# Two transformer layers on one core: value product with stationary values, bias by copies into PSUM, first-stage evacuation split over two engines

### Which function is being tuned?

```python
x = x + xattn0(layernorm(x), ctx, ctx, ctx)   # A: (gelu(n @ ctx.T) * (n @ ctx.T)) @ ctx, per sequence
x = x + ffn0(layernorm(x))                    # B: bit_linear 128->512, depthwise conv over 3 rows + bias, silu, bit_linear 512->128
x = x + xattn1(layernorm(x), ctx, ctx, 16)    # C: 16 heads of 8, rope on q and k, alibi bias, softmax, @ v
x = x + ffn1(layernorm(x))                    # D: bit_linear 128->512, gelu, bit_linear 512->128

def bit_linear(x, w):
    # rows of x rounded to 8 bits by their largest absolute value, w rounded to -1, 0, 1 times a scale
    return act_quant(x) @ weight_quant(w).T
```

### What does the change do?

A: the product goes into a plain tile `hg` by one VectorE instruction, the last product works on halves of 64 rows, the context transposes go first in TensorE's group (so `cT` has two buffers), and ScalarE evacuates half of `nT`. B: the bias is no product any more; once, it is spread over 128 rows into `biasb`, and from the second group on it is copied into the PSUM bank (by ScalarE for even tiles, VectorE for odd ones) before the nine products add to it. The first rounding goes to GpSimd (`quant_v`); VectorE's group starts with the input maximum, and the rest of the input's rounding (`dequant_in`) follows the first hidden tile. C: the values become the stationary operand (32 columns), the exponentials move; the output comes out transposed, is copied to SBUF (`evac_o`), transposed back (`tr_o`), and multiplied by the inverse sums in one instruction. The value copies are four instead of two.

```diff
@@ VectorE, A
-                V.tensor_copy(nT[:, :, :], ps[:, 0, :].rearrange("p (t q) -> p t q", t=G)).then_inc(a_nT, 1)
+                V.tensor_copy(nT[:, 0:2, :], ps[:, 0, 0:2 * P].rearrange("p (t q) -> p t q", t=2)).then_inc(a_nT, 1)
...
-                    for b in range(2):
-                        r = slice(SEQ * b, SEQ * (b + 1))
-                        o = V.tensor_tensor(hbd[r, :, SEQ * b:SEQ * (b + 1)], ps[r, 2, 0:G * SEQ].rearrange("p (t q) -> p t q", t=G),
-                                            g1[r, :, :], ALU.mult)
-                    o.then_inc(a_h, 1)
+                    V.tensor_tensor(hg[:, :, :], ps[:, 2, 0:G * SEQ].rearrange("p (t q) -> p t q", t=G), g1[:, :, :], ALU.mult).then_inc(a_h, 1)
@@ VectorE, B
-                    for t in range(G):
-                        o = V.tensor_scalar(vq[:, t, :], n[:, p, t, :], qs[:, t:t + 1], MAGIC, ALU.mult, ALU.add)
-                    o.then_inc(w["q_chain"], 1)
-                    v.wait_ge(w["q_chain"], qc * i + 4)
+                def dequant_in(i):
+                    v.wait_ge(w["v_q"], i + 1)
+                    wait(v, w["front_tr"], i)
                     for t in range(G):
                         o = V.tensor_scalar(vq[:, t, :], vq[:, t, :], MAGIC, nabs[:, t:t + 1], ALU.subtract, ALU.mult)
...
+                def seed(i, t):
+                    V.tensor_copy(ps[:, HBANK[t], :], biasb[:, :]).then_inc(seed_v, 1)
...
                     if s not in PAIRED:
                         hid_scale(i, t, 1)
+                        if t % 2 and there(i + 1):
+                            seed(i, t)
...
-                    if there(i - 2):
+                    if s == "D" and there(i - 2):
                         add_out(i - 2, p)
                     if there(i + 1):
                         in_abs(i + 1, 1 - p)
                         scale_in(i + 1, 1 - p)
-                        quant_in(i + 1, 1 - p)
+                    if s == "B" and there(i - 2):
+                        add_out(i - 2, p)
                     if there(i):
                         hid(i, 0)
+                    if s == "B" and there(i + 1):
+                        dequant_in(i + 1)
@@ VectorE, C
+                def evac_o(T, t):
+                    v.wait_ge(c_av, T + 1)
+                    wait(v, c_otr, T - 1)
+                    V.tensor_copy(OT[:, t % 2, :, :].rearrange("p s q -> p (s q)"), ps[:, 6, 0:2 * P]).then_inc(c_OT, 1)
...
-                    for b in range(2):
-                        for hp in range(2):
-                            src = slice(SEQ * hp, SEQ * (hp + 1))
-                            o = V.tensor_tensor(
-                                O[SEQ * b:SEQ * (b + 1), p, t, :].rearrange("p (h w d) -> p h w d", w=2, d=HD)[:, :, hp, :],
-                                values_out(t)[src, :, b, HD * hp:HD * (hp + 1)],
-                                rden[src, t % 2, :, b:b + 1].broadcast_to([SEQ, HEADS // 2, HD]), ALU.mult)
-                    o.then_inc(c_o, 1)
+                    V.tensor_tensor(O[:, p, t, :].rearrange("p (q x d) -> p q x d", x=2, d=HD),
+                                    values_out()[:, :, 0:2 * HD].rearrange("p q (x d) -> p q x d", x=2),
+                                    rden[:, t % 2, :, :].unsqueeze(3).broadcast_to([P, PAIRS, 2, HD]), ALU.mult).then_inc(c_o, 1)
...
+                        if there(i - 1):
+                            evac_o(T - 4, t)
                         if there(gn):
                             evac_k(T + 1, t1)
@@ GpSimd, B
+                def quant_v(i, p):
+                    g.wait_ge(w["in_scale"], i + 1)
+                    POOL.tensor_tensor(spare2[:, :], qs[:, 0:1], qs[:, 0:1], ALU.mult)
+                    for t in range(G):
+                        o = POOL.tensor_scalar(vq[:, t, :], n[:, p, t, :], qs[:, t:t + 1], MAGIC, ALU.mult, ALU.add)
+                    o.then_inc(w["v_q"], 1)
...
                         if s == "B":
-                            low(i + 1)
+                            quant_v(i + 1, 1 - p)
...
                     if there(i):
                         quant(i, 0, p)
+                    if s == "B" and there(i + 1):
+                        low(i + 1)
@@ ScalarE
+                if there(i + 1):
+                    a.wait_ge(a_ctr, i + 2)
+                    S.copy(cT[:, 1 - p, :, :], ps[:, 1, :].rearrange("p (t q) -> p t q", t=G)).then_inc(a_cT, 1)
                 if there(i):
                     a.wait_ge(a_x1, i + 1)
...
                 if there(i + 1):
-                    a.wait_ge(a_ctr, i + 2)
-                    S.copy(cT[:, :, :], ps[:, 1, :].rearrange("p (t q) -> p t q", t=G)).then_inc(a_cT, 1)
+                    a.wait_ge(a_ntr, i + 2)
+                    S.copy(nT[:, 2:4, :], ps[:, 4, 0:2 * P].rearrange("p (t q) -> p t q", t=2)).then_inc(a_nT2, 1)
...
+                def seed(T, t):
+                    a.wait_ge(w["hid_act"], T + 1)
+                    S.copy(ps[:, HBANK[t], :], biasb[:, :]).then_inc(seed_a, 1)
...
                             back(T - lag, (t - lag) % 2)
+                        if s == "B" and t % 2 == 0 and there(i) and there(i + 1):
+                            seed(T, t)
@@ TensorE, before B
+                for t in range(G):
+                    o = T_.matmul(ps[:, HBANK[t], :], ones33[:, :], bias33[:, :], start=True, stop=True)
+                o.then_inc(bias_mm, 1)
@@ TensorE, A
-                        o = T_.matmul(ps[:, 3, t * D:(t + 1) * D], hbd[:, t, :], ctxb[:, (c - 1) % CBUF, t, :], start=True, stop=True)
+                        for b in range(2):
+                            r = slice(SEQ * b, SEQ * (b + 1))
+                            o = T_.matmul(ps[r, 3, t * D:(t + 1) * D], hg[r, t, :], ctxb[r, (c - 1) % CBUF, t, :], start=True, stop=True)
@@ TensorE, B
+                        wait(t_, seed_v if t % 2 else seed_a, 2 * (i - 1) + t // 2 + 1)
...
-                                T_.matmul(hid, vT[:, p, tap, vh, 2 * t:2 * t + 2, :].rearrange("p b q -> p (b q)"), convT[:, wh, tap, :],
-                                          start=first_mm, stop=False)
-                                first_mm = False
-                        T_.matmul(hid, ones33[:, :], bias33[:, :], start=False, stop=True).then_inc(w["hid"], 1)
+                                o = T_.matmul(hid, vT[:, p, tap, vh, 2 * t:2 * t + 2, :].rearrange("p b q -> p (b q)"), convT[:, wh, tap, :],
+                                              start=False, stop=(tap, wh) == (2, 1), skip_group_check=True)
+                        o.then_inc(w["hid"], 1)
@@ TensorE, C
-                    wait(t_, c_o, T - 1)
-                    for q in range(HEADS // 2):
-                        at = ((q % 2) * 4 + q // 2) * P
-                        o = T_.matmul(ps[:, 6 + k, q * VW:q * VW + AVN], pT[:, k, at:at + P], vx[:, p, t, q * VW:q * VW + AVN],
-                                      start=True, stop=True)
+                    wait(t_, c_OT, T)
+                    for half in range(2):
+                        for b in range(2):
+                            for u in range(4):
+                                q = 4 * half + u
+                                at = ((q % 2) * 4 + q // 2) * P + b * SEQ
+                                w = (b * PAIRS + q) * VW
+                                o = T_.matmul(ps[VROWS * u:VROWS * (u + 1), 6, half * P + b * SEQ:half * P + (b + 1) * SEQ],
+                                              vx[:, p, t, w:w + VROWS], pT[:, k, at:at + SEQ], start=True, stop=True)
                     o.then_inc(c_av, 1)
+                def tr_o(T, k):
+                    t_.wait_ge(c_OT, T + 1)
+                    wait(t_, c_o, T)
+                    for half in range(2):
+                        o = T_.transpose(ps[:, 7, half * P:(half + 1) * P], OT[:, k, half, :], ident)
+                    o.then_inc(c_otr, 1)
...
                             s2(T - 2, t % 2, ts)
+                        if there(i - 1):
+                            tr_o(T - 4, t % 2)
```

More of the change, by code:

```diff
@@ L30 @@
 SLOT = 32
-VW = 2 * (2 * HD + 1)
-AVN = 96
+PAIRS = HEADS // 2
+VW = 2 * HD + 2
+VROWS = 32
 EPS = 1e-5
@@ L129, in program @@
         bias33 = sb("bias33", [33, HID], F16)
+        biasb = sb("biasb", [P, HID])
         wk = sb("wk", [P, 2, 3, CH, D], F16)
@@ L145, in program @@
         nT = sb("nT", [P, G, P])
-        cT = sb("cT", [P, G, P])
+        cT = sb("cT", [P, 2, G, P])
         g1 = sb("g1", [P, G, SEQ])
-        hbd = sb("hbd", [P, G, P])
+        hg = sb("hg", [P, G, SEQ])
         nabs = sb("nabs", [P, G])
@@ L170, in program @@
         kp = sb("kp", [P, 2, G, HEADS, SLOT], F16)
-        vx = sb("vx", [P, 2, G, HEADS // 2 * VW + AVN - VW])
+        vx = sb("vx", [P, 2, G, 2 * PAIRS * VW + VROWS - VW])
         qqT = sb("qqT", [P, 2, 2, 4, P], F16)
@@ L175, in program @@
         pT = sb("pT", [P, 2, 2 * HID])
-        rden = sb("rden", [P, 2, HEADS // 2, 2])
+        OT = sb("OT", [P, 2, 2, P])
+        rden = sb("rden", [P, 2, PAIRS, 2])
```

(109 more changed lines are left out.)

### Where does the old version spend its time?

How to read it: one execution, slowest core, us unless ns; L and a number is a source line. 1 busy time by engine, 2 the same in 40 slices (tenths; PEclk the granted TensorE clock), 3 DMA queues, 4 the chain that set the end, 5 groups by cost and what they waited for, 6 DMA issues and landing times.

```text
span 698.7 us, 21093 instructions
## 1 busy us (share of the span) xinstructions
PE 576.8 (83%) x7334; PEld 406.1 (58%) x7334; DVE 571.7 (82%) x2027; ACT 505.7 (72%) x844; POOL 425.9 (61%) x682
## 2 busy tenths in 40 slices
PE   2567749999999999759989799999999948776675
PEld 2456624444444444338878688888888835444443
DVE  4789966787878785586999879999999668989984
ACT  3347667777777877567978678888887558889884
POOL 5222234545454543796878858888876048888874
PEclk9779969999999999957999989999999875558656
DMA  9912120000000000000100000000000000111111
GB/s 260 287 47 63 44 61 1 2 1 1 0 0 2 0 2 0 1 16 18 33 18 18 19 18 18 18 17 18 4 3 3 2 1 16 46 31 30 35 43 46
DMA packets 33178, 21.75 MB, mean 31 GB/s; under 512 B 1729, under 2 KB 30913, under 8 KB 33090
## 3 DMA queue, kind: packets, MB, share of 16 engines
q1 hardware_dynamic: 31216, 19.50, 9.6%
q10 hardware_dynamic: 1874, 1.06, 0.5%
HBM read 16.36 MB, written 4.19 MB: 29 GB/s over the span
## 4 chain that ended last, share of the span: by engine, by line
PE 40%; DVE 30%; issue 12%; POOL 7%; ACT 6%; DMA 3%; SPq 1%; DVEq 1%; ACTq 0%; POOLq 0%
PE ps L937 17%; DVE qp L494 7%; DVE kbd L486 6%; PE ps L1043 5%; PE ps L960 5%; DVE O L509 4%; DVE stats L347 4%; PE ps L951 3%; PE ps L940 3%; DMA X<-in_x 3%; ACT hqT L749 2%; PE ps L985 2%; POOL hq L585 2%; PE ps L923 2%; POOL vhl L576 2%
## 5 line engine op out<-in xcount | busy, mean ns | idle before, releaser
L937 PE MATMUL ps<-convT,vT 128*128 128x512 f16 x576 | 137.5, 384 | 1.2 <-ACT vT L732 1.2
L1043 PE MATMUL ps<-vx,pT 128*128 128x96 f32 x1024 | 134.5, 287 | 0.0
L703 ACT ACTIVATE n<-X,nbias,rstd 128x128 f32<-128x128 f32 (+1 forms) x256 | 105.1, 483 | 33.7 <-POOL nbias L554 33.3
L1043 PEld LDWEIGHTS ps<-vx,pT 128*128 128x128 f32 x1024 | 123.9, 198 | 2.6
L434 DVE TENSOR_REDUCE habs<-h 128x1 f32<-128x512 f32 x128 | 85.5, 680 | 47.7 <-ACT h L743 37.9
L552 POOL TENSOR_TENSOR rstd<-veps,mhalf 128x4 f32<-128x4 f32 x64 | 64.7, 1011 | 70.7 <-DVE veps L363 61.8
L806 ACT COPY qqT<-ps 128x1024 f16<-128x1024 f16 (+1 forms) x66 | 65.0, 985 | 43.5 <-PE ps L985 42.4
L585 POOL TENSOR_SCALAR hq<-h,hs 128x512 f16<-128x512 f32 x128 | 88.6, 693 | 10.1
L749 ACT ACTIVATE hqT<-ps 128x512 f16<-128x512 f16 x128 | 76.0, 594 | 21.5 <-PE ps L951 19.2
L937 PEld LDWEIGHTS ps<-convT,vT 128*128 128x128 f16 x576 | 52.9, 99 | 57.9 <-ACT vT L732 5.2
L960 PE MATMUL ps<-wT,hqT 128*128 128x128 f16 x512 | 61.1, 254 | 22.8 <-ACT hqT L749 22.6
(11 more groups left out here) (105 smaller groups left out, 1159.1 us busy)
## 6 DMA issues: line engine op xcount, KB each, us to landing
ctxb<-in_ctx SPq DMA_DIRECT2D x32, 256.0 KB, 3.0
out<-X SPq DMA_DIRECT2D x16, 256.0 KB, 2.3
wall<-in_L_ffn_w ACTq DMA_DIRECT2D x4, 256.0 KB
qp<-in_operand_pads SPq DMA_DIRECT2D x8, 128.0 KB, 4.2
kp<-in_operand_pads SPq DMA_DIRECT2D x8, 128.0 KB, 3.1
X<-in_x SPq DMA_DIRECT2D x1, 512.0 KB, 5.4
tables<-in_rope_tables SPq DMA_DIRECT2D x1, 321.0 KB, 5.9
pad<-in_operand_pads SPq DMA_DIRECT2D x1, 288.0 KB, 17.0
```

What stands on the lines that cost most here:

```text
L703: o = S.activation(n[:, p, t, :], xt_(i, t), ACT.Identity, bias=nbias[:, p, t:t + 1], scale=rstd[:, p, t:t + 1])
L937: T_.matmul(hid, vT[:, p, tap, vh, 2 * t:2 * t + 2, :].rearrange("p b q -> p (b q)"), convT[:, wh, tap, :], start=first_mm, stop=False)
L1043: o = T_.matmul(ps[:, 6 + k, q * VW:q * VW + AVN], pT[:, k, at:at + P], vx[:, p, t, q * VW:q * VW + AVN], start=True, stop=True)
```

### How fast was the old version?

| what | us |
|---|---|
| median of 3 runs (lowest to highest) | 698.91 (696.68 to 699.06) |
| profiled execution, its own time | 700.49 |
| span of the profiled execution | 698.7 |
| busy over the span: TensorE, VectorE, ScalarE, GpSimd | 576.8, 571.7, 505.7, 425.9 |
| stage A, 30 to 70 us: TensorE, VectorE, ScalarE, GpSimd busy; granted clock | 28.50, 37.24, 22.12, 9.99 of 40; 0.81 |
| stage D, 590 to 640 us: the same | 38.12, 45.68, 42.89, 41.37 of 50; 0.58 |
| first convolution product of B starts, last one starts | 100.7, 289.8 |
| chain of work that ended last: TensorE, VectorE, issue, GpSimd, ScalarE | 40%, 30%, 12%, 7%, 6% |

### Faster or slower?

The kernel now needs 6.3% less time.

The kernel after takes 653.4 us (median of 4, 652.01 to 656.23) against 697.79 us for the kernel before beside it: ratio 0.937, interval 0.9329 to 0.9412. The profiled execution took 656.23 us, its span is 654.4 us.

A forecast was written before the change was run, and what follows sets the result against it. Bounds taken: TensorE in the convolution stage, VectorE in the attention and first stages (then ScalarE in the first). Savings of 12.5 + 7 + 13 = 32.5 us, less a microsecond for building bias copies, gave 668 us, range 650 to 686.

The forecast's parts named there:

- the attention stage: Attention: one normalising product plus a copy replace four products on VectorE, 0.2 us less a tile, 13 us over 64 tiles.
- the convolution stage: Convolution: dropping the bias product shortens TensorE's group, 0.8 us a group after waits, 15 groups, 12 to 13 us.
- the untouched last stage: Last stage of the kernel: not touched by the change, so no gain or loss was counted.
- four of 0.222 us against 0.29 and 0.42: Attention, VectorE: four normalising products of 0.222 us become one of about 0.29 plus a copy of about 0.42.
- only gives it slack: Attention: TensorE's work falls from 2.0 to an estimated 1.5 us a tile, which was said to give it only slack.
- where 1.5 were forecast: Attention, TensorE: 16 records a tile (2.0 us) become narrow products and two transposes, estimated at 1.5 us.
- the 0.32 forecast from the start of the bias product: Convolution: the bias product holds TensorE from 215.14 to 215.46, so 0.32 us a tile would go.
- the 0.8 that was counted: Convolution: gain per group of four tiles, 0.8 us of the 1.3 saved on TensorE, the rest eaten by waits.
- The first stage: First stage: VectorE loses 0.75 of 3.7 us; 0.5 us gained for each of 14 groups, 7 us before bias copies.
- ScalarE become the limit: First stage: ScalarE takes half of a 0.69 us copy, stands near 3.0 us a group and becomes the limit.
- The rival: Attention: TensorE gets half clock over a third of tiles, about 2 us lost each, kernel near 710 us; slower: chance 0.06.

### Why the total was right and its terms were not

The forecast was 668 us (650 to 686), the kernel took 653.4, 3.4 us inside the lower end. The direction was right; that the time fell into a range 36 us wide owes something to luck. In the profiles the attention stage gave 34 us where 13 were forecast, the convolution stage 6 where 12.5 were, and the untouched last stage took 2.5 us more.

**The main cause.** In the attention stage, four normalising products a tile became one product and one copy on VectorE, which before had no gap in its full stretches. With the attention part of the change alone the kernel took 664.8 us, 35 less than before. The forecast took the lengths of the records: four of 0.222 us against 0.29 and 0.42, so 0.2 us a tile and 13 us in all. That step failed. What counts on a full engine is the distance from one start to the next: the four products held VectorE for 0.96 us, product and copy hold it for 0.57, because the next instruction starts 0.06 to 0.08 us before the record of these two ends, and the four of before did not overlap at all (0.236 us from start to start). That is 0.39 us in the tile without layer norm work (3.16 to 2.76 us), and 64 times it is 25 us. The rest came in the tiles with layer norm work, 4.90 to 4.16 us in the longest, part of it in a four-column step that waits for GpSimd (the last section), 1.15 us before and 0.97 after. Four tiles in a row went from 15.48 to 13.28 us (341.52 to 354.80), and 16 times 2.2 us is 35, about what the stage gained. With the product cut into four pieces again and all else of the change kept, the stage went from 218 back to 253 us and the kernel to 687.1 us. These pieces, cut so that each reads and writes the same half of the rows, came 0.18 us apart with records of 0.218; what kept the four of before from overlapping was not tried.

**The second half of it, which the forecast dismissed.** The forecast said that TensorE's shorter value product "only gives it slack". It is needed. Before, one tile was 3.46 us of TensorE work without a wait, beside a mean of 3.87 us on VectorE; the two were near level. With two products of 64x128 in place of the four in the kernel before, 0.33 us a tile less on VectorE and TensorE as it was, the kernel took 682.1 us beside 700.1: 18 us, after which TensorE was busy 28 of 28 us and set the stage at 3.45 us a tile. The stage lost 19 us so; the other 15 of the 34 need TensorE's shortening too (1.87 us of value products before, 1.02 of transposes and value products after, where 1.5 were forecast). From VectorE's first write of the keys (`kbd`) to its last 229.5 us passed with VectorE's saving alone and 217.5 in the kernel after, so 12 of the 15 us lie there and 3 in the filling and emptying of the stage. Put back from the other side, the same: with half of the value products issued twice TensorE had 40 us more to do in the stage, which grew by 11, and the kernel took 661.9 us; with all of them issued twice it had 64 us more, the stage grew by 32, and the kernel took 687.0. So the gain belongs to both engines, and no sum over one of them gives it.

The Trainium skill, "TensorEngine Tiling (Array Packing)", section "Key Properties", says that different tiles of the array can load weights and multiply in parallel. The trace agrees: 32 records with 32 stationary and 64 moving columns, placed in four column tiles, took 0.65 us, and 16 records with 128 stationary and 96 moving columns 2.02 us; a moving column cost 0.32 ns in place of 1.31, about a quarter. The runs do not separate this from the shorter weight loads (records of 112 ns in place of 198).

**The convolution stage.** The mechanism was right: the bias product goes, TensorE's tile gets shorter, and waits eat part of it. In three of the four tiles of a group below TensorE's tile is 2.39 us long where it was 2.81: 0.42 us, more than the 0.32 forecast from the start of the bias product, because the nine products before it also end sooner, 1.94 us from the first to the next instruction instead of 2.04. But in a group of four tiles TensorE then waits for GpSimd's low half of the input. Timeline after, TensorE in one group:

```profile
194.24 0.62 PE L967 MATMUL ps<-pad,vhl 128*128 128x128 f16 x8 [0.77 <-POOL vhl L584]
...
194.69 2.11 PE L981 MATMUL ps<-convT,vT 128*128 128x512 f16 x9
...
197.08 2.21 PE L981 MATMUL ps<-convT,vT 128*128 128x512 f16 x9
...
199.57 2.11 PE L981 MATMUL ps<-convT,vT 128*128 128x512 f16 x9
...
201.96 2.11 PE L981 MATMUL ps<-convT,vT 128*128 128x512 f16 x9
...
205.28 0.62 PE L967 MATMUL ps<-pad,vhl 128*128 128x128 f16 x8 [0.77 <-POOL vhl L584]
```

The group is 11.04 us (194.24 to 205.28) where 10.1 would follow from the products; before it was 11.7. So 0.7 us a group were gained, close to the 0.8 that was counted, and 8 to 10 us in all: three kernels of this study with the same convolution code (the normalising product in four, value products doubled) took 179.0 to 180.7 us from the first to the last product, against 189.1 before. This profile has 183.3: in the last group TensorE waited 3.2 us, since ScalarE took the next stage's layer norm first (3.2 in those three as well, 1.9 before), and then ran the next nine products at the half clock (4.05 us in place of 2.11), as it did with nine of the first group (3.59). So the 6 us of this profile are low, and the forecast's 12.5 were high. With the rounding back on VectorE the kernel took 651.3 us: that part of the change brought nothing that can be told.

**The first stage** gave 6.4 us of 6 forecast, bias copies included, but not for the reason given: the forecast had ScalarE become the limit with about 3.0 us a group. The row of the kernel after for 30 to 70 us (busy: TensorE, its weight loads, VectorE, ScalarE, GpSimd):

```profile
30.00:70.00 40.00, 34.14 (x416) 26.45 (x412) 35.52 (x178) 29.14 (x74) 12.69 (x21) 0.87 0.30 88
```

VectorE is still the busiest with 35.5 of 40 us, TensorE follows with 34.1, and ScalarE has 29.1, about 2.4 us of a group of 3.26. What bounds the stage now was not tried; the number was luck in part. **The last stage** was longer by 2.5 us with no change in it; over the eight profiles of this study, all with the same code there, it took 131.7 to 136.0 us, so this is its own spread. **The rival**, a lower clock in a less filled attention stage, which would have cost some 40 us, did not occur in the kernel after: it had 1.00 in its full stretches, and less only in the group with the long wait told at the end and where the stage fills and empties.

### What carries over to other kernels?

Price an instruction on a full engine by the distance between starts in the trace, not by the length of its record: turning four small VectorE products into one product and one copy saved twice what the records said. Before counting a saving on the busiest engine, look for a place where that engine runs ahead, and read there how long the second engine's tile is: that length is where the saving stops. If both are shortened together, the gain can be larger than either gives alone.

### What did the runs show of the hardware?

A VectorE step of four columns can cost nearly as much as one of a thousand (1.21 us). The negated mean (128x4) takes 0.17 us in the convolution stage and up to about 1 us in the attention stage, while GpSimd is in a two-input product:

```profile
195.71 0.17 DVE L366 TENSOR_SCALAR nmean<-mv 128x4 f32<-128x4 f32 x1
...
440.03 1.27 POOL L630 TENSOR_TENSOR ra<-ctxb,tables 128x512 f32<-128x512 f32 x1
...
440.34 0.98 DVE L366 TENSOR_SCALAR nmean<-mv 128x4 f32<-128x4 f32 x1
```

It ends at 441.32, when GpSimd's product does (441.30). The Trainium skill, "SBUF — State Buffer", section "Who interferes with whom", says that VectorE's copies, casts and scalar operations can need the port pair that it shares with GpSimd and then block until the other's instruction is done; these rows agree.

More instructions on TensorE brought idle time that no wait explains: 0.9 us ahead of the value products in the kernel after, 12.2 with half of them doubled, 23.4 with all; in the whole attention stage 9.9, 29.7 and 38.5. What it is was not tried.

One group of four tiles in the middle of the attention stage is longer than its neighbours in every trace: 20.26 us beside 15.48 in the kernel before, 20.46 beside 13.28 after, 16.87 beside 13.28 with the attention part alone. In the kernel after TensorE stands idle in it for 4.81 and then 2.21 us, again for nothing that the profile shows. What it is was not tried either.

With the normalising products in four pieces, TensorE, which was busy 185.2 of the stage's 253.5 us (171.3 of 218.2 after), was granted 0.79 over 32 us of the attention stage: stretches at 2.4 GHz and at 1.2 GHz, one of the latter right behind a wait of 1.0 us for VectorE's copy. In the kernel after the stretch from 427 to 453 us had 1.00.
